# Seven first places for raw weights, an earlier variance, two steps per addition at the hand-over and moved weight casts in an eight-core macaron block

**Profiler page.** How to read it: one execution, slowest core, us unless ns; L and a number is a source line. 1 busy time by engine, 2 the same in 40 slices (tenths; PEclk the granted TensorE clock), 3 DMA queues, 4 the chain that set the end, 5 groups by cost and what they waited for, 6 DMA issues and landing times.

```text
span 4319.7 us, 64689 instructions; the slowest of 8 cores (4311.5 to 4319.7 us)
## 1 busy us (share of the span) xinstructions
PE 4261.4 (99%) x19644; PEld 1916.3 (44%) x19644; DVE 3206.8 (74%) x4799; ACT 1909.0 (44%) x3128; POOL 337.3 (8%) x714
## 2 busy tenths in 40 slices
PE   7999999999999999999999999999999999999999
PEld 3444444444444444444444444444444444444444
DVE  6878878787788875888877777876766667676755
ACT  6633444444444435666665656442332424242311
POOL 0010101010100101110101001000000000000000
PEclk9999999999999999999999999999999999999999
DMA  9997979797977865233321213657585756667474
GB/s 286 301 296 210 285 217 285 221 299 222 279 240 240 264 225 189 92 108 106 97 87 60 88 59 119 209 193 234 182 263 175 255 185 233 214 203 238 166 231 150
DMA packets 224737, 864.12 MB, mean 200 GB/s; under 512 B 27232, under 2 KB 55952, under 8 KB 219024
## 3 DMA queue, kind: packets, MB, share of 16 engines
q1 hardware_dynamic: 179280, 702.63, 50.2%
q0 software_dynamic: 45120, 157.37, 13.0%
HBM read 721.47 MB, written 159.38 MB: 204 GB/s over the span
## 4 chain that ended last, share of the span: by engine, by line
PE 89%; DMA 3%; DVE 3%; issue 2%; SPq 1%; ACT 1%; DVEq 0%; ACTq 0%; POOL 0%; POOLq 0%
PE ps L505 62%; PE ps L552 25%; DMA xe_t<-x 1%; DVE h_t L1149 1%; SPq L1791 1%; PE ps L522 1%; PE ps L540 1%; DMA bt_t<-wr 1%; DMA w_t<-ws_s 1%; PE ps L491 0%; DMA xn_s<-bt_t 0%; PE ps L570 0%; DMA x_t<-x 0%; DVE x_t L1211 0%; DVE ln_t L985 0%
## 5 line engine op out<-in xcount | busy, mean ns | idle before, releaser
L505 PE MATMUL ps<-bt_t,w_t 128*128 128x512 bf16 x6720 | 1464.5, 379 | 8.9 <-ACT cp_t L727 3.8
L505 PE MATMUL ps<-h_t,w_t 128*128 128x512 bf16 x6720 | 1460.2, 379 | 10.7 <-DVE x_t L1211 10.5
L505 PEld LDWEIGHTS ps<-h_t,w_t 128*128 128x128 bf16 x6720 | 656.8, 98 | 806.0 <-issue 15.4
L505 PEld LDWEIGHTS ps<-bt_t,w_t 128*128 128x128 bf16 x6720 | 652.7, 98 | 812.6 <-issue 35.7
L727 ACT ACTIVATE cp_t<-ps 128x512 f32<-128x512 f32 x720 | 429.0, 597 | 1115.7 <-PE ps L505 1015.9
L1149 DVE SCALAR_TENSOR_TENSOR h_t<-ps,b_t,cp_t 128x512 bf16<-128x512 f32 x720 | 536.3, 750 | 409.3 <-PE ps L505 360.0
L1211 DVE TENSOR_TENSOR x_t<-x_t,ps 128x512 f32<-128x512 f32 x600 | 410.4, 684 | 257.8 <-PE ps L505 256.9
L552 PE MATMUL ps<-h_t,w_t 128*128 128x512 bf16 x2048 | 445.0, 379 | 0.9 <-ACT h_t L775 0.5
L552 PE MATMUL ps<-bt_t 128*128 128x512 bf16 x1920 | 416.8, 379 | 0.0
L1175 DVE TENSOR_TENSOR h_t<-h_t 128x1024 bf16<-128x1024 bf16 x512 | 329.7, 685 | 25.9 <-ACT h_t L721 10.8
L552 PEld LDWEIGHTS ps<-h_t,w_t 128*128 128x128 bf16 x2048 | 200.3, 98 | 243.0 <-issue 2.5
(11 more groups left out here) (145 smaller groups left out, 3375.8 us busy)
## 6 DMA issues: line engine op xcount, KB each, us to landing
w_t<-ws_s SPq DMA_DIRECT2D x480, 896.0 KB, 6.2
xs_t<-x_s POOLq DMA_DIRECT2D x144, 256.0 KB, 5.9
ws_s<-w_t SPq DMA_DIRECT2D x224, 128.0 KB, 7.5
xe_t<-x_s POOLq DMA_DIRECT2D x112, 256.0 KB, 6.5
x_s<-x_t SPq DMA_DIRECT2D x56, 512.0 KB, 14.5
xout<-x_t SPq DMA_DIRECT2D x56, 512.0 KB, 7.4
x_t<-x_s SPq DMA_DIRECT2D x56, 512.0 KB, 7.9
x_t<-x SPq DMA_DIRECT2D x48, 512.0 KB, 16.9
```

The source lines that it names most:

```text
L505: ins = e.matmul(ps[bank[key]][:], wsl[r % NW][:, col:col + P], rhs, start=(k == 0 and prod in (P1, P2, P7)), stop=(k == nk - 1), skip_gro ...
```

**Old kernel.**

| what | before |
|---|---|
| time, median of 3 runs | 4312.88 us (4311.8 to 4314.58) |
| profiled execution, its own time | 4321.27 us |
| span of the slowest core in the profile | 4319.7 us |
| spans of the 8 cores | 4311.5 to 4319.7 us |
| TensorE (PE) busy | 4261.4 us, 99% of the span |
| VectorE (DVE) busy | 3206.8 us, 74% |
| ScalarE (ACT) busy | 1909.0 us, 44% |
| PE busy in 0 to 100 us, 100 to 300 us | 75.3 us, 190.7 us |
| mean granted TensorE clock, 80 to 90, 90 to 100, 100 to 110 us | 0.75, 0.84, 0.89 |
| DMA share in 30 to 40, 40 to 50, 50 to 60, 60 to 70 us | 0.80, 1.03, 0.98, 1.01 |
| DMA share in 160 to 170, 170 to 180, 180 to 190 us | 0.99, 0.52, 0.96 |

**Reference program.**

```python
# x: (32, 2048, 1024) float32
x = x + 0.5 * ffn(layernorm(x), w1, b1, w2, b2)
x = x + hawk(layernorm(x), w_in, w_conv, b_conv, w_gates, b_gates, forget_base, w_out)
x = x + 0.5 * ffn(layernorm(x), w1, b1, w2, b2)

def ffn(x, w1, b1, w2, b2):          # 1024 -> 4096 -> 1024
    return relu(x @ w1 + b1) @ w2 + b2

def hawk(x, ...):                    # the mixer
    gate, xa = split(x @ w_in.T)
    xc = causal_depthwise_conv(xa, w_conv, 4) + b_conv
    forget, inp = split(xc @ w_gates.T + b_gates)
    alpha = exp(-8 * softplus(forget_base) * sigmoid(forget))
    u = sqrt(1 - alpha ** 2 + 1e-6) * sigmoid(inp) * xc
    h = scan(h = alpha * h + u)      # along time
    return (gelu(gate) * h) @ w_out.T
```

**Change tried.** The first seven raw weight blocks (before: five) have places of their own; the two new places lie in the buffers `xe_t` and `bt_t`. The ring of three places that serves the later units starts at unit 7 instead of unit 5. Tile 2's first four granules load as before, its last four wait until unit 6 is prepared. Tile 2's variance is computed behind unit 20 on VectorE instead of behind unit 21, and ScalarE finishes its statistics at the eleventh eviction of the second up stage instead of the seventh. In the last two groups of the first pair's last down stage, VectorE does two background steps per addition instead of three. The 20 pieces of the mixer's weight casts were issued between granules; now four of them are issued in each of the passes 1 to 6, each behind a product of the up 1 stage, and the granules of the tiles behind come after them in the queue.

```diff
@@ -31,7 +31,7 @@
 GRAN = 4 * P
 NPREP = 32
 NRAW = 3
-AHEAD = 5
+AHEAD = 7
 NXA = 4
 NXO = 5
 
@@ -284,7 +284,8 @@
     raw = [bt_t[:, 4096 + i * 2048:4096 + (i + 1) * 2048].rearrange("p (a b) -> p a b", b=GRAN)
            for i in range(2)] + [ln_t[:, 0:4, :]]
 
-    raw_h = [h_t[:, o:o + 2048].rearrange("p (a b) -> p a b", b=GRAN) for o in (12288, 10240, 8192)]
+    raw_h = [place_t[:, o:o + 2048].rearrange("p (a b) -> p a b", b=GRAN)
+             for place_t, o in ((h_t, 12288), (h_t, 10240), (h_t, 8192), (xe_t, 0), (bt_t, 10240))]
     s1_t = [xs_t[:, 2 * i, :] for i in range(2)]
     s2_t = [xs_t[:, 2 * i + 1, :] for i in range(2)]
 
@@ -614,7 +615,10 @@
             xx = granule(n, c)
             if n in early:
                 dst = early[n][:, c, :]
-                if n == 3 and c == 0:
+                if n == 2 and c == 0:
+                    w.wait_ge("acast", 5)
+                    w.wait_ge("sums", 5, 4)
+                elif n == 3 and c == 0:
                     w.wait_ge("lnd", 2, "x", KC - 1)
                     w.wait_ge("lna", 2, "sq", KC - 1)
             else:
@@ -703,7 +707,7 @@
             w.wait_ge("unit", *key)
             w.wait_ge("b1h")
             if (hf, m) == (0, 4):
-                w.wait_ge("sums", AHEAD - 1, 4)
+                w.wait_ge("sums", 4, 4)
             c = 2 * m + row
             e.activation(hh8[:, m % 8, HID[row, side], :], ps[bank[key]][:], AF.Relu, scale=0.5,
                          bias=b1h_t[:, c:c + 1]).then_inc(S.sig("act", "hid", *key[1:]), 1)
@@ -853,7 +857,7 @@
                         cast_square(3, 4 + (i - 7) // 4)
                     if i == 2:
                         stat_a(2)
-                    elif i == 6:
+                    elif i == 10:
                         stat_b(2)
                 elif i == 1:
                     blocks(2)
@@ -928,7 +932,7 @@
         t = n % 16
         if n < 4:
 
-            return [] if n < 2 else [("acast", NPREP - 2), ("sums", NPREP - 2, 4)]
+            return [] if n < 2 else [("acast", NPREP - 1), ("sums", NPREP - 1, 4)]
         if n in (4, 5):
             return [("unit", "fu", 1, 15, 1, 1)]
         if n // 16 == 0:
@@ -1396,7 +1400,7 @@
 
         def norm_steps(u):
 
-            if u == 21:
+            if u == 20:
                 yield from variance(2)
             if 9 <= u < 16:
                 yield next(norm2)
@@ -1429,7 +1433,7 @@
                 pass
 
         for hf in (0, 1):
-            for i in range(19 if hf else AHEAD, 16 * hf + 11):
+            for i in range(19 if hf else 5, 16 * hf + 11):
                 prepare(i)
                 if i % 16 in (6, 8, 10):
                     hidden_sums(0, 0, hf, (8 * hf + i % 16 - 6, 8 * hf + i % 16 - 5))
@@ -1443,8 +1447,8 @@
                     elif hf == 1 and m == 2:
                         work = itertools.chain(preparing((NPREP - 1,)), second_pair())
                 add_seven(hf, m, prod)
-                for _ in range(3 if hf == 1 and m >= 2 else 2):
-                    next(work, None)
+                next(work, None)
+                next(work, None)
         for _ in work:
             pass
 
@@ -1522,8 +1526,11 @@
                 pn, pc = prior
                 w.wait_ge("lna", pn, "sq", pc)
                 w.wait_ge("lnd", pn, "x", max(pc, 1))
+            elif n == 2 and c < 4:
+                w.wait_ge("stat", 1, "q")
             elif n == 2:
-                w.wait_ge("stat", 1, "q")
+                w.wait_ge("acast", 6)
+                w.wait_ge("sums", 6, 4)
             elif n == 4 and c < 4:
                 w.wait_ge("acast", NPREP - 1)
                 w.wait_ge("sums", NPREP - 1, 4)
@@ -1671,8 +1678,6 @@
                 for i, n in enumerate(ns):
                     for c in range(firsts if i == 0 else 0, KC):
                         load_granule(n, c)
-                        if i and c % 4 == 3:
-                            next(hawk_weights, None)
                     if left and i == 0:
                         keep(left[0])
                         keep(left[1])
@@ -1681,10 +1686,13 @@
                     keep(ns[1])
                     load_xn(0)
                     load_xn(1)
+                if behind:
+                    for m in (9, 11, 13, 15):
+                        w.wait_ge("unit", "ffn", f, p, "u", 1, m, P3)
+                        next(hawk_weights, None)
                 for n in behind:
                     for c in range(KC):
                         load_granule(n, c)
-                    next(hawk_weights, None)
 
 
     def sync(e):
```

**Estimate beforehand.** TensorE, busy 4261 of 4320 us, was taken as the bound, so changing the first 260 us returns only idle time and lowered-clock cost; 3.5 + 3.5 + 2 - 0.5 = 8.5 us gave 4304.5 us, 80% range 4298 to 4311.5.

**Effect.** The edit hardly moved the run time (-0.35%).

The changed kernel takes 4299.79 us (median), the kernel before 4315.85 us in the same comparison: a ratio of 0.9965, 95% interval 0.9954 to 0.9976, which is a gain of about 15 us.

A forecast was written before the change was run, and what follows sets the result against it.

The forecast's parts named there:

- the new place of the mixer's weight casts: Six passes: casts leave the granules' queue, but tiles behind load late, directly behind a 1 MB cast; 0.5 us net cost.
- The strongest way to the other side: Six passes: late granules hold VectorE, additions come late, TensorE stops about 3 us per pass; 4322 us; chance of slower 0.08.
- Seven places: First pair, raw weights requested sooner: unit 9's stop goes, most of unit 10's stays; 3.5 us net gain.
- the stop of 3.6 us for unit 9: TensorE's wait before 86.6 us for unit 9's raw weights, requested some 20 us sooner with seven places; this stop goes.
- about 1 us of lowered clock back: Matmuls behind unit 9's stop, run at the lowered clock, give back about 1 us more.
- unit 10 is requested no sooner: Before 99.5 us: unit 10's request still waits for unit 7, so most of the 5.0 us stop stays.
- takes back part of the first gain: The remaining stop before 99.5 us, on unit 10 and hidden sums, takes back part of unit 9's gain; 3.5 us net.
- The variance: Tile 2's variance, a unit sooner on VectorE and later on ScalarE, removes TensorE stops of 1.6 and 1.9 us: 3.5 us.
- Two steps per addition: Hand-over: three steps per addition hold TensorE's banks, waits 3.5 us in all; two steps return about 2 us.

**Why the prediction was right on the time and missed the largest part of the gain.**

The forecast was 4304.5 us within 4298 to 4311.5 us; the kernel took 4299.79 us. The time lies in the range and the direction is right, but the sum of 8.5 us was made of the wrong pieces, and the largest was missing. The measured gain is 15 to 16 us, nearly twice the forecast. That the time still fell inside the range, 1.8 us from its lower end, is in part luck: a missed gain of about 7 us was partly made up for by a gain of 3.5 us, counted for the seven places, that by the end of the kernel is not there.

**The main cause of the measured gain, about half of it, is the new place of the mixer's weight casts.** The forecast charged this move 0.5 us as a cost, since the granules of the tiles behind would load later and directly behind a cast. Moved alone onto the kernel before, it shortened the mean core span from 4308.3 to 4301.6 us, 6.7 of the 14.0 us that the whole change gives (4294.3 us); by the medians it is 9 of 16 us, by the ratio 6 us with an interval of 1 to 12. In the profiles it shortened passes 2 to 5 from 200.3, 199.5, 199.5 and 198.6 us to 196.4 us each, 12.3 of 23.3 us. Two casts stood among the granules of the second normalised tile in the down 0 stage, where the residual's stores and loads and the weight stream keep the DMA engines full. A granule took 22.9 us to land there and VectorE sat 6.4 us for one; with the casts moved it took 10.5 us and nobody waited. It needs casts and crowding together. All granules early with no cast beside cost nothing (196.4 us in each pass, DMA share 1.00, a granule in 11.5 us). Casts between the granules with the other granules held back cost 3.8 us over the four passes in the profile and 4.5 to 5.8 us in the mean core span. How much the early granules add to the casts' cost stays open.

The kernel before shows this loss by itself. TensorE's waits after 560 us come to some 14 us, in entries of 1.8 us and less, and the largest group is for VectorE's additions to the residual (on this core six of the seven waits stand in passes 3 to 5):

```profile
PE ps L505 <- DVE x_t L1211: 9.1, 7, 1.8
```

The forecast expected gains from the first pair alone. In either kernel the 20 casts last for passes 1 to 5 (four in each), not 1 to 6; pass 6 of before, with the same early granules and no cast, takes 196.4 us where passes 2 to 5 take 198.6 us and more.

**The strongest way to the other side**, late granules that hold VectorE for 3 us in each of six passes, did not come: the passes agree on all cores to 0.1 us. The granules are asked for when the up 1 stage ends and VectorE has its operand differences to do first; in pass 3 ScalarE waited 12.3 us for the first of them, VectorE for none.

The DMA page of the Trainium skill ("DMA: Bandwidth & Descriptors", section "Issuing engines are not separate DMA queues") says that DMAs started by SyncE, ScalarE or GpSimd run on the same 16 engines and interleave. The trace agrees: with GpSimd's casts and early granules in the stage the weight slots on SyncE's queue took 24.3 us to land, with the early granules alone 13.2 us, with neither 8.8 us.

**Seven places.** The forecast took 3.5 us net: the stop of 3.6 us for unit 9 gone, about 1 us of lowered clock back, part of it lost again at unit 10. The stop went, and the step "unit 10 is requested no sooner" held: it was asked for at 76.1 us, before at 77.5 us. But TensorE, now early, stopped 4.1 us more ahead of it, and the next stop stayed whole (5.3 us for 5.0), so the step "takes back part of the first gain" failed: it took back nearly all. Five places instead of seven, all else as changed, cost about 1.5 us up to the second down stage and nothing over the whole kernel: the mean core span is 4294.4 us for 4294.3 us. The places help more while the variance and the steps are old: there, with the casts moved in both kernels, the mean span is 4301.6 us with five places and 4299.1 us with seven.

**The variance.** The forecast took 3.5 us, the sum of two stops. The stops are gone, but putting the variance back cost about 2.6 us: with seven places the wait of ScalarE is 6.6 us instead of 9.2 us, so there was less to win. With five places the variance and the second down stage's start go together as forecast: 206.7 us with the old variance, 203.1 us with the new one, 3.6 us. The forecast thus counted part of the same idle time in both terms: up to the second down stage places and variance together give 5.2 us (206.7 to 201.5) or 6.4 us (from 207.9), where it added 3.5 and 3.5.

**Two steps per addition.** The forecast took 2 of 3.5 us of waits. Measured: the hand-over takes 49.7 us for 53.3 us on every core, 3.6 us, and all the waits but 0.6 us went. The mechanism is right and the size too small; why two steps return nearly all of it was not tried.

The three parts in the first pair thus give back 10.4 us in the profiles where the terms added to 9 us, but 7.3 us in the mean core spans (4301.6 to 4294.3 us); between these two kernels pass 6 and the stretch from pass 7 to the end of the mixer take back 0.8 us. The casts' move gives 12.3 us in the profiles and 6.7 us in the spans, where the forecast had a cost of 0.5 us. The profiled execution of before was 5.4 us slower than its median; why its passes lose more than in the median execution was not tried.

**What to carry to other kernels.**

Cut a long kernel into passes and compare equal ones before weighing a change: a pass that takes 196.4 us where its neighbours take 199.5 us names a loss that no list of waits shows as large. Place DMAs that nobody waits for where the other queues are slack and space them out: behind the products of the up 1 stage, at DMA share 0.75 and 10 to 12 us apart, the same casts landed in 7 to 11 us and no pass lost time, while four at once at a pass's end cost the next pass 10 us and more. Weigh them by the time they keep the engines busy, an estimated 5 us each here, not by their bytes. Count an idle time once: two terms that shorten the same wait do not add up. And where loads are granted in the order of use, an earlier request moves the stop to the first unit whose request did not move.

**What the runs showed of the hardware.**

A casting DMA from DRAM to DRAM is slow for its bytes; whether the cast or the way from DRAM to DRAM makes it so was not separated. With 20 of them in a row (float32 read, 0.5 MB of bfloat16 written each), the windows and the queues of the kernel without casts in passes 1 to 6 show, from 1600 to 1690 us:

```profile
1600.00:1690.00 90.00, 24.33 (x113) 10.88 (x111) 10.31 (x15) 0.00 (x0) 0.20 (x4) 0.65 1.01 116
```

```profile
q0 software_dynamic: 2620, 9.55, 96.9%
```

All 16 engines were full (share 1.01) and moved 116 GB/s, counted by the bytes written (a cast reads twice as many), where the granules and weights of pass 3 moved 309 GB/s at share 1.00. 9.55 MB in 90 us is 18 casts of 0.52 MB, an estimated 4.9 us of all engines for one. TensorE waited 87.7 us for the mixer's weights:

```profile
PE ps L553 <- DMA bt_t<-wh_s: 87.7, 1, 87.7
```

Two casts in a stage are thus an estimated 10 us of full DMA engines, which fits the 11 to 12 us by which a granule's landing came later (22.9 us for 11.5 us with the early granules alone, 10.5 us in the changed kernel).
